# Score stage of a graph-attention kernel: transfers of target numbers to all partitions issued three groups sooner in the queue of transfers

### Which function is being tuned?

```
xl = (x @ Wl).reshape(n, H, D)
xr = (x @ Wr).reshape(n, H, D)
msg = xl[src] + xr[dst]
act = jnp.where(msg > 0, msg, NEG_SLOPE * msg)
e = jnp.einsum('ehd,hd->eh', act, att)
m = jax.ops.segment_max(e, dst, num_segments=n)
...
q = (x @ Wq + bq).reshape(b, s, H, HD)
k = (x @ Wk + bk).reshape(b, s, H, HD)
v = (x @ Wv + bv).reshape(b, s, H, HD)
kv = jnp.einsum('bshd,bshe->bhde', _phi(k), v)
```

### Which lines change?

In SyncE's loop over the groups, `local(b)` is issued at g = 2b - 3 instead of g = 2b. Its own wait, for the masks of the groups that used its buffer before (`s_mt` at 2(b - 1)), stays.

```diff
                 for g in range(max(LAST_G, DONE[-1]) + 7):
-                    if g % LB == 0 and g // LB >= 2 and g < NG:
-                        local(g // LB)
+                    ahead = g + 2 * LB - 1
+                    if ahead % LB == 0 and ahead // LB >= 2 and ahead < NG:
+                        local(ahead // LB)
                     if g < NG:
                         keep(g)
```

### What did one profiled run look like?

One profiled execution on the slowest core, in us unless ns is written; L12 is line 12 of the kernel. 1 busy time (PEld: TensorE's weight loads), 2 busy tenths in 40 slices (PEclk: granted clock), 3 DMA queues, 4 the chain that ended last, 5 costly groups with the idle time before them and its releaser, 6 DMA issues. The chain is left out here.

```text
span 1110.0 us, 16637 instructions
## 1 busy us (share of the span) xinstructions
PE 989.4 (89%) x5061; PEld 803.6 (72%) x5061; DVE 861.1 (78%) x1452; ACT 626.4 (56%) x1391; POOL 388.8 (35%) x397
## 2 busy tenths in 40 slices
PE   2597889999999999999966899999995798999974
PEld 1585789999999999999952588888883344455432
DVE  5865567988888888788888887979863768877886
ACT  3264466676666666666642678888882333344331
POOL 0211777777777777777600000000001100000000
PEclk9889989999999999999987699999997898999986
DMA  9354688988888899898625588899881433333223
GB/s 241 50 188 106 193 250 269 280 273 286 255 288 265 274 297 304 272 289 269 203 81 210 152 253 264 282 279 285 261 243 69 108 97 92 75 90 96 58 35 56
DMA packets 108075, 220.27 MB, mean 198 GB/s; under 512 B 24412, under 2 KB 56757, under 8 KB 107881
## 3 DMA queue, kind: packets, MB, share of 16 engines
q1 hardware_dynamic: 86565, 153.86, 42.1%
q0 software_dynamic: 19920, 55.84, 22.2%
q10 hardware_dynamic: 1508, 9.52, 2.5%
HBM read 157.22 MB, written 72.50 MB: 207 GB/s over the span
## 5 line engine op out<-in xcount | busy, mean ns | idle before, releaser
L985 POOL DMA_INDIRECT score_gath<-xl_rows,misc x324 | 338.4, 1044 | 105.1 <-issue 95.8
L1025 PE MATMUL score_ps_m<-x_hi,score_w_hi 128*128 128x416 f32 (+1 forms) x576 | 209.6, 364 | 2.3 <-DVE score_w_lo L1178 2.3
L1026 PE MATMUL score_ps_m<-x_lo,score_w_hi 128*128 128x416 f32 (+1 forms) x576 | 204.4, 355 | 0.0
L1027 PE MATMUL score_ps_m<-x_hi,score_w_lo 128*128 128x416 f32 (+1 forms) x576 | 204.0, 354 | 0.0
L1624 PE MATMUL ps_all<-agg_gath,agg_hot 128*125 128x256 f32 x648 | 183.6, 421 | 0.1
L1676 ACT ACTIVATE agg_gath<-agg_gath,prob 128x64 f32<-128x64 f32 x648 | 158.4, 337 | 5.8 <-DMA agg_gath<-edge_rows 5.5
L1157 DVE TENSOR_TENSOR score_zb<-score_gath,score_ps_x 128x1024 f32<-128x1024 f32 x81 | 98.7, 1219 | 71.1 <-PE score_ps_x L1008 59.6
L1624 PEld LDWEIGHTS ps_all<-agg_gath,agg_hot 128*125 128x125 f32 x648 | 101.2, 192 | 28.4 <-issue 20.4
L1626 PE MATMUL ps_all<-ext,agg_hot 128*125 128x18 f32 x324 | 118.8, 367 | 0.0
L1025 PEld LDWEIGHTS score_ps_m<-x_hi,score_w_hi 128*128 128x128 f32 x576 | 109.7, 190 | 4.6 <-issue 2.9
L1026 PEld LDWEIGHTS score_ps_m<-x_lo,score_w_hi 128*128 128x128 f32 x576 | 109.8, 191 | 1.0
(11 more groups left out here) (317 smaller groups left out, 1611.7 us busy)
## 6 DMA issues: line engine op xcount, KB each, us to landing
edge_rows<-score_gath SPq DMA_DIRECT2D x81, 520.0 KB, 3.7
agg_gath<-edge_rows SPq DMA_DIRECT2D x81, 520.0 KB, 5.7
local_bc<-local_rows SPq DMA_DIRECT2D x40, 224.0 KB
score_gath<-xl_rows,misc POOLq DMA_INDIRECT x324, 4.6
xb_rows<-in_x ACTq DMA_DIRECT2D x1, 5000.0 KB, 19.1
phi_c<-phi_rows SPq DMA_DIRECT2D x10, 500.0 KB, 4.6
xb_rows<-in_L_mix_bo POOLq DMA_DIRECT2D x10, 500.0 KB, 7.8
x_bo<-xb_rows SPq DMA_DIRECT2D x10, 500.0 KB
```

Source lines behind the costliest of these rows:

```text
L985: nc.gpsimd.indirect_dma_start(out=gath[:, g % GS, q, :], out_offset=None, in_=xl_rows, in_offset=bass.IndirectOffsetOnAxis(ap=src_idx[:, ...
L1025: pe.matmul(acc, w_hi[:, i % 2, kk, :], x_hi[:, kk, cols], start=(kk == 0), stop=False)
L1026: pe.matmul(acc, w_hi[:, i % 2, kk, :], x_lo[:, kk, cols], start=False, stop=False)
L1027: mm = pe.matmul(acc, w_lo[:, i % 2, kk, :], x_hi[:, kk, cols], start=False, stop=(kk == KC - 1))
```

### What were the times without the change?

| | |
|---|---|
| time, median of 3 runs | 1112.55 us (1110.95 to 1114.08) |
| profiled execution, its own time | 1111.74 us |
| its span | 1110.0 us |
| TensorE busy, share of the span | 89% |
| VectorE / ScalarE / GpSimd busy | 78% / 56% / 35% |
| mean granted TensorE clock | 0.944 |
| score stage | about 110 to 565 us |

### What was predicted before the run?

TensorE was taken as the bound, fully busy from 200 us on. Up to 6.1 us won early was given back, leaving 1112.6 - 1.0 = 1111.6 us, 8 in 10 between 1106.5 and 1115.5.

### Faster or slower?

The edit cost 1.6% of the run time.

The changed kernel is slower: 1130.15 us in the median (1125.51 to 1134.94) against 1112.09 us (1109.2 to 1116.73), in ten runs of each. The ratio is 1.0158, 95% interval 1.0134 to 1.0181, so about 17.6 us (1.58% of 1112.09 us) were added. The profiled execution of the changed kernel has a span of 1125.9 us, 15.9 us above that of before.

A forecast was written before the change was run, and what follows sets the result against it.

The forecast's parts named there:

- The start of the stage: TensorE's gaps before groups 4 and 6: up to 6.1 us won at the first, given back at the second.
- 1 us saved because the weights no longer share the queue: Third weight panel's load: 1 us saved of the 4.87 us from issue to use, without numbers issued right behind it.
- ScalarE's later waits for target numbers cost nothing: From 200 us on, TensorE is busy 100 us of 100, so later mask waits cost nothing.
- The new stop in SyncE's queue: SyncE waits for a mask at every second group; some twelve more 3 us waits of VectorE, absorbed by its slack.
- the strongest way to a slower time: Late loads hold up VectorE or weights; TensorE loses about 0.5 us at each of twelve, ending at 1118 us.

### Why the prediction missed

The forecast was no change, 1111.6 us within 1106.5 to 1115.5 us; measured were 1130.15 us, and 1.58% more than before.

- **The start of the stage: right in its core.** The forecast said that TensorE's gap of 4.37 us before the product of group 4 goes, but the gap before that of group 6 grows from 1.75 to about 7.9 us, because ScalarE's order holds that mask behind the third weight panel, whose load still waits for write-back 5. In the changed kernel the first gap is gone and the second is 8.31 us, ending at 153.64 us against 153.58 us. With only that first transfer issued sooner the kernel took 1111.72 us, ratio 0.9999 (0.9985 to 1.0013). The weights did not come sooner (used at 150.22 us against 150.06 us), and no gain was made; what sooner weights would bring, no run shows.
- **1 us saved because the weights no longer share the queue: wrong.** From issue to use they took 150.22 - 144.59 = 5.6 us, not less than the 4.9 us of before.
- **ScalarE's later waits for target numbers cost nothing: right.** ScalarE's waits for target numbers, 25.7 us after 140 us, were off TensorE's path, so issuing those transfers sooner could bring nothing. With the transfers issued by ScalarE these waits were gone altogether and the time stayed (ratio 1.0006).
- **The new stop in SyncE's queue: seen, but thought to be absorbed. This is the step that failed.** The forecast counted some twelve more waits of VectorE for a table load, of 3 us each, 36 us in all, and set 15 us of slack in 100 against them. There came 13 more (19 against 6), and the total rose by 50.0 us, from 8.7 to 58.7 us. The slack was real as an average, but it lay in small pieces: from 160 to 560 us VectorE waited for TensorE 51.7 us in 45 waits of 1.1 us, none over 2.5 us. A wait for a table of up to 6.73 us comes in one piece; VectorE then delays ScalarE's next step, and with it the mask, and TensorE, which had no slack at all, stops. In that stretch VectorE waited 46.3 us more for tables (55.0 against 8.7 us) and 31.1 us less for TensorE: 15.2 us were not absorbed, although 20.6 us of waits for TensorE were left. With the same transfers issued by ScalarE, no wait for a table was over 2.4 us, and their 15.7 us were absorbed. That the length of a single wait decides, and not only their sum, is read from these rows and shown by no run of its own; one wait of 3.7 us in the kernel before cost nothing that shows. From 160 to 560 us TensorE's gaps add up to 10.4 us, against 0.9 us before, and the largest, of 3.63 us, was followed by about 5.5 us at half the clock. The forecast did name this path as the strongest way to a slower time, but with a chance of 0.13 for slower and a price of 0.5 us for each of twelve waits, 1118 us in all; the loss was about three times as large.

**The main cause of the measured outcome (1130.15 us against 1112.09 us):** the early transfer of target numbers waits, in SyncE's program, for a mask that has only just been computed (stops for masks 5.4 us before, 288.3 us after). It holds up the table loads behind it, and VectorE waits for them 58.7 us instead of 8.7 us. With the table loads issued two groups sooner and all else of the change kept, the kernel took 1110.63 us (ratio 0.9993, 0.9973 to 1.0013); with the table loads issued two groups later and nothing of the change, it took 1145.58 us (ratio 1.0268); with the same early transfers issued by ScalarE, so that SyncE does not stop, 1111.72 us (ratio 1.0006). The traces of single executions show both waits for the table and spans:

| kernel | VectorE's waits for the table, us | span, us |
|---|---|---|
| changed, table loads two groups sooner | 0 | 1109.6 |
| before, only the first transfer sooner | 4.4 | 1108.2 |
| before | 8.7 | 1110.0 |
| changed, transfers issued by ScalarE | 15.7 | 1112.5 |
| changed | 58.7 | 1125.9 |
| before, table loads two groups later | 80.9 | 1141.7 |

The first four spans differ by 4.3 us, less than the times of one kernel do (1107.65 to 1115.7 us for the first of the table); up to 15.7 us of waits no loss shows, at 58.7 us it does.

The Trainium skill, "Trainium Architecture — The Big Picture", in the section "Inside one NeuronCore", says that each engine has its own instruction stream and that they synchronize only through semaphores. By that rule, the trace agrees: the same transfer with the same semaphore wait cost 17.6 us in SyncE's stream and nothing measurable in ScalarE's, where the mask that it waits for has just been issued.

What stays open is whether a late VectorE makes the next stop of SyncE longer and so feeds its own lateness. The chain of semaphores allows it, but no run separates it. The kernel with later table loads was slow with hardly any stops for masks (12.7 us), but there too VectorE's lateness may come back, by another way: GpSimd's gathers, for which SyncE waits, waited 35.2 us for VectorE, against 4.1 us before.

### What carries over to other kernels?

Before a transfer is moved forward in a queue that many share, ask what its own wait will be released by at the new place, and list what stands behind it: the loads with the least lead are the first to be late. A lead is read from the timeline as the time from issue to the moment that the reader is ready, and is to be held against the time to landing. Look not only at the sum of an engine's slack but at the pieces in which it lies: here pieces of up to 2.5 us took in waits of up to 2.4 us, and waits of up to 6.73 us reached TensorE, which then paid for work at half the clock as well.

### What was not expected of the hardware?

A `w_peak` load of 256 KB took a median of 5.6 us from issue to landing in the kernel before, with a spread from 2.6 to 8.4 us, while the transfer engines were 87% busy. One such load was issued 2.1 us before VectorE was ready for it in the changed kernel, less than even the quickest of them took; in the kernel before it was issued 8.4 us ahead of its use, just what the slowest took. VectorE's waits of 8.7 us in 6 in the kernel before show that even there the lead was short at times.

After TensorE's gap of 8.31 us in the changed kernel the granted clock was 0.52 over the 10 us from 150 to 160, against 0.83 over the same stretch of the kernel before, where the gap was 1.75 us. The kernel before had its first gap, of 4.37 us, some 10 us earlier, and 0.83 over 140 to 150 us behind it, against 0.97 in the changed kernel. So a gap that is merged from two can cost more slow time than the later one alone did; in the kernel with only the first transfer sooner (0.94 and 0.55 in these stretches) the time came out even.
